# Row maxima by DMA transpose and a second accumulating product, in a two-batch attention and feed-forward kernel

### Which function is being tuned?

```python
def reference(x, ctx_768, Wq, Wk, Wv, Wo, bo, w_gate, w_up, w_down):     # x (16,256,256), ctx (16,256,192), float32
    x = x + xattn(layernorm(x), ctx_768, Wq, Wk, Wv, Wo, bo)
    x = x + ffn(layernorm(x), w_gate, w_up, w_down)
    return x

def xattn(tokens, context, Wq, Wk, Wv, Wo, bo):                          # 16 heads of 16
    Q, K, V = split_heads(tokens @ Wq), split_heads(context @ Wk), split_heads(context @ Wv)
    attn = softmax(einsum('bhnd,bhmd->bhnm', Q, K) * 16 ** -0.5)
    return merge_heads(einsum('bhnm,bhmd->bhnd', attn, V)) @ Wo + bo

def ffn(x, w_gate, w_up, w_down):                                        # weights int32 / 127, hidden 768
    return (silu(x @ (w_gate / 127).T) * (x @ (w_up / 127).T)) @ (w_down / 127).T
```

### Which lines change?

The identity products and ScalarE's copy are gone. For each step SyncE's queue issues one DMA transpose of neg_max (128x256, float16) into one of six tiles max_rows. Each second-score bank is then written by two products: one with q_stack (start), one with max_rows (stop). Pairs run four steps behind instead of three. The copies of batch 0's weighed values move from VectorE to ScalarE, with two banks in turn. The reduction over the whole of the down weights (largest_down, 128x1536 float16) moves from after step 15 to after step 2, and the load of these weights is issued earlier. Batch 1's stacking transfers move from SyncE's queue to those of ScalarE and GpSimd. The way out of batch 0 works tile by tile in two banks, and the run-out has one pair more, in another order.

```diff
-LAG = 3
+LAG = 4
+LARGEST_STEP = 2
...
+            def turn_max(s):
+
+                if s >= MAX_ROWS:
+                    sp.wait_ge(pair_scored, s - MAX_ROWS + 1)
+                sp.wait_ge(reduced_max, 2 * (s + 1))
+                sp.dma_start_transpose(max_rows[s % MAX_ROWS][:],
+                                       neg_max[s % NEG_MAXES][:].rearrange("q h c -> q (h c)")).then_inc(
+                                           max_turned[s % MAX_ROWS], 16)
...
-            stack_keys(1, slice(0, DK), DK + 1, k_stacked[1])
-            stack_queries(1, slice(0, DK), DK + 1, q_stacked[1])
+            for s in range(STEPS):
+                turn_max(s)
...
             rstd_of(1)
+            pool.wait_ge(k_half, 16 * 3)
+            load_weights(range(2, 3), w16, w16_loaded, 16)
...
             for s in range(STEPS):
                 if 0 < s - TAIL <= NT:
                     divide(0, s - TAIL - 1)
-                for n in range(QUADS):
-                    if s == weigh_step(n, NT - 1) + 1:
-                        copy_pv(n)
                 reduce_max(s)
-            largest_down()
+                if s == LARGEST_STEP:
+                    largest_down()
...
-            def copy_max(s):
-
-                act.wait_ge(max_transposed, s + 1)
-                if s >= AUGS:
-                    act.wait_ge(pair_scored, s - AUGS + 1)
-                nc.scalar.activation(q_aug[s % AUGS][:], bank(MAXIMA_BANK)[:, 0:N], ACT.Copy).then_inc(max_copied, 1)
...
-            def transpose_max(s):
...
-                nc.tensor.matmul(bank(MAXIMA_BANK)[:, 0:N], ident16[:], q_stack[b][:, column(b, p), :], start=True, stop=False)
-                pe.wait_ge(reduced_max, 2 * (s + 1))
-                for h in range(NT):
-                    last = nc.tensor.matmul(bank(MAXIMA_BANK)[:, P * h:P * (h + 1)],
-                                            neg_max[s % NEG_MAXES][:, h, :], ident16[:], start=False, stop=(h == NT - 1))
...
             def pair_ready(s):
 
-                pe.wait_ge(max_copied, s + 1)
+                pe.wait_ge(max_turned[s % MAX_ROWS], 16 * (s // MAX_ROWS + 1))
...
+            def score_pair(s, e, k, maxima):
 
                 b, p = divmod(s, PAIRS)
+                query = max_rows[s % MAX_ROWS][half(e)].rearrange("r h q -> r (h q)") if maxima else (
+                    q_stack[b][half(e), column(b, p), :])
                 last = nc.tensor.matmul(bank(SCORE_BANK[s % 2] + e)[:, N * k:N * (k + 1)],
                                         k_stack[b][half(e), column(b, p), P * k:P * (k + 1)],
-                                        q_aug[s % AUGS][half(e), :], start=True, stop=True)
+                                        query, start=not maxima, stop=maxima)
...
+            def scores(s):
+
+                max_ready(s, 0)
+                pair_ready(s - LAG)
+                for h in range(NT):
+                    score_max(s, 0, h)
+                    score_pair(s - LAG, 1, 0, h == NT - 1)
+                for h in range(NT):
+                    score_pair(s - LAG, 0, 0, h == NT - 1)
+                    score_pair(s - LAG, 1, 1, h == NT - 1)
+                max_ready(s, 1)
+                for h in range(NT):
+                    score_pair(s - LAG, 0, 1, h == NT - 1)
+                    score_max(s, 1, h)
...
+            pair_scores(STEPS - 4)
+            project_o(0, 1)
             pair_scores(STEPS - 3)
-            transpose_max(STEPS - 1)
-            project_o(0, 1)
-            pair_scores(STEPS - 2)
-            pair_scores(STEPS - 1)
             for n in range(QUADS, 2 * QUADS):
-                if n == 2 * QUADS - 2:
+                if n == QUADS + 1:
+                    pair_scores(STEPS - 2)
+                if n == 2 * QUADS - 1:
+                    pair_scores(STEPS - 1)
                     count_flags()
```

More of the change, by code:

```diff
@@ L38 @@
 SLOTS = HALF // HD
-AUGS = 4
+MAX_ROWS = 6
 VW = 32
@@ L71, in block_program @@
         ident = sb("ident", [P, P], F32)
-        ident16 = sb("ident16", [P, P], F16)
         power = sb("power", [P, NT], F32)
@@ L91, in block_program @@
         k_stack = per_batch(sb, "k_stack", [P, PAIRS, N], F16)
-        q_aug = [sb(f"q_aug{n}", [P, N], F16) for n in range(AUGS)]
+        max_rows = [sb(f"max_rows{n}", [P, NT, P], F16) for n in range(MAX_ROWS)]
         v_pad = sb("v_pad", [P, TILES, H, VW], F32)
@@ L143, in block_program @@
         SCORE_BANK = (2, 4)
[L144 to L148, removed]
+        PV_BANK = (6, 7, 6, 7, 0, 1, 0, 2)
+        OUT_BANK = ((6, 7), (4, 5))
         FLAG_BANK = 3
-        GU_BANK = (0, 1, 3, 7)
+        GU_BANK = (1, 3, 7, 0)
         Y_BANK = ((6, 2), (4, 5))
@@ L157, in way_out @@
         def way_out(b, t):
-            return bank((FIRST_PROJECTED_BANK, LAST_OUT_BANK)[b][t])[:, 0:DK * P]
+            return bank(OUT_BANK[b][t])[:, 0:DK * P]
         x_loaded, ctx_loaded = per_batch(sem, "x_loaded"), per_batch(sem, "ctx_loaded")
@@ L180, in block_program @@
         scored_max, reduced_max = sem("scored_max"), sem("reduced_max")
-        max_transposed, max_copied = sem("max_transposed"), sem("max_copied")
-        ident16_ready, pool_ready = sem("ident16_ready"), sem("pool_ready")
+        max_turned = [sem(f"max_turned{n}") for n in range(MAX_ROWS)]
+        k_low_stacked = sem("k_low_stacked")
         pair_scored, pair_exp = sem("pair_scored"), sem("pair_exp")
@@ L197, in weigh_step @@
         def weigh_step(n, k):
[L199 to L203, removed]
+            return 2 * n + LAG + 2 + (k if n < QUADS - 1 else 0)
         TAIL = weigh_step(QUADS - 1, NT - 1) + 1
-        OUT_STEP = TAIL + NT
-        PROJECT_STEP = OUT_STEP + 1
         def column(b, p):
@@ L334, in _ @@
             rstd_of(1)
+            pool.wait_ge(k_half, 16 * 3)
+            load_weights(range(2, 3), w16, w16_loaded, 16)
             pool.wait_ge(k_hi, DK + 1)
             second_low(0, k_l, k_h, k_lo)
-            pool.wait_ge(q_stacked[0], 16 * 3)
+            pool.wait_ge(queries_blank, NB)
+            pool.wait_ge(keys_blank, NB)
+            pool.wait_ge(k_lo, DK + 1)
+            place(pool, k_stack[1], k_l[1], 3, k_low_stacked)
             load_weights(range(1), w16, w16_loaded, 16)
@@ L342, in _ @@
             second_low(1, q_l, q_h, q_lo)
-            pool.wait_ge(q_stacked[1], 16 * 3)
-            load_weights(range(1, 3), w16, w16_loaded, 16)
+            for r in (1, 3):
+                place(pool, q_stack[1], q_h[1], r, q_stacked[1])
+            pool.wait_ge(q_lo, DK + 1)
+            place(pool, q_stack[1], q_l[1], 2, q_stacked[1])
+            load_weights(range(1, 2), w16, w16_loaded, 16)
             pool.wait_ge(bo_loaded, 16)
@@ L430, in reduce_max @@
                 elif s >= NEG_MAXES:
-                    dve.wait_ge(max_transposed, s - NEG_MAXES + 1)
+                    turned = s - NEG_MAXES
+                    dve.wait_ge(max_turned[turned % MAX_ROWS], 16 * (turned // MAX_ROWS + 1))
                 for e in range(2):
@@ L436, in reduce_max @@
                                             negate=True).then_inc(reduced_max, 1)
-            def copy_pv(n):
-                dve.wait_ge(pv_ready, n + 1)
-                nc.vector.tensor_copy(o_t[0][:, n, :], bank(PV_BANK[n])[:, 0:N]).then_inc(pv_copied, 1)
             def copy_last_pv():
@@ L463, in divide @@
                 n = NT * b + t
-                heads = bank(FIRST_OUT_BANK if b == 0 else LAST_OUT_BANK[t]).rearrange("p (h c) -> p h c", h=H)
+                heads = bank(OUT_BANK[b][t]).rearrange("p (h c) -> p h c", h=H)
                 dve.wait_ge(back_ready, n + 1)
@@ L472, in xt_low_second @@
                 tile_low(xt_h[b], xt_l[b], b, t, xt2_hi, xt2_lo)
[L474 to L477, removed]
             def residual_attn(b, t):
@@ L543, in _ @@
             count_flags()
-            first_xt_low_second()
+            for t in range(NT):
+                xt_low_second(0, t)
             copy_last_pv()
@@ L626, in copy_pv @@
                 act.wait_ge(pv_ready, n + 1)
-                nc.scalar.activation(o_t[1][:, n - QUADS, :], bank(PV_BANK[n])[:, 0:N], ACT.Copy).then_inc(pv_copied, 1)
+                b, g = divmod(n, QUADS)
+                nc.scalar.activation(o_t[b][:, g, :], bank(PV_BANK[n])[:, 0:N], ACT.Copy).then_inc(pv_copied, 1)
             def tile_high(hi, b, t, ready, done):
@@ L657, in _ @@
             nc.scalar.activation(table_out[:], eps[:], ACT.Exp)
-            nc.scalar.activation(ident16[:], ident[:], ACT.Copy).then_inc(ident16_ready, 1)
             copy_xt(0)
@@ L672, in _ @@
             first_v_copy()
[L674 to L689, removed]
-            exp_pair(STEPS - 1)
[L691 to L695, removed]
+            act.wait_ge(queries_blank, NB)
+            act.wait_ge(k_hi, DK + 1)
+            for r in (1, 2):
+                place(act, k_stack[1], k_h[1], r, k_stacked[1])
+            second_q_whole()
+            for t in reversed(range(NT)):
+                second_v_copy(t)
```

(114 more changed lines are left out.)

### What does the profiler show before the change?

One profiled execution on the slowest core, in us unless ns is written; L12 is line 12 of the kernel. 1 busy time (PEld: TensorE's weight loads), 2 busy tenths in 40 slices (PEclk: granted clock), 3 DMA queues, 4 the chain that ended last, 5 costly groups with the idle time before them and its releaser, 6 DMA issues.

```text
span 73.0 us, 1558 instructions; the slowest of 8 cores (72.2 to 73.0 us)
## 1 busy us (share of the span) xinstructions
PE 65.8 (90%) x579; PEld 43.6 (60%) x579; DVE 49.3 (67%) x113; ACT 41.1 (56%) x82; POOL 31.4 (43%) x42
## 2 busy tenths in 40 slices
PE   0999898999999899999999899999999999999800
PEld 0999555756553343434544555548888888889400
DVE  4525707527859978989899999724769782596720
ACT  0530223275548998788687988668392562476200
POOL 5953500306670009999999990300054716000000
PEclk9999999999999999999999999999999999999998
DMA  0899973633546920299200000000000000040040
GB/s 0 160 229 237 229 241 125 179 108 108 210 20 78 258 89 0 40 174 186 43 0 4 0 9 0 0 0 0 0 9 0 0 0 0 0 144 0 0 146 15
DMA packets 5944, 5.56 MB, mean 76 GB/s; under 512 B 560, under 2 KB 5168, under 8 KB 5936
## 3 DMA queue, kind: packets, MB, share of 16 engines
q1 hardware_dynamic: 3600, 3.28, 16.1%
q0 software_dynamic: 1328, 1.18, 11.9%
q10 hardware_dynamic: 1008, 0.98, 5.4%
HBM read 4.52 MB, written 0.52 MB: 69 GB/s over the span
## 4 chain that ended last, share of the span: by engine, by line
PE 70%; DVE 12%; DMA 6%; ACT 3%; issue 3%; POOL 1%; DVEq 0%; ACTq 0%
PE banks L940 15%; PE banks L869 11%; PE banks L792 8%; DMA x<-in_x 6%; DVE neg_max L434 5%; PE banks L910 5%; PE banks L954 5%; PE banks L737 4%; PE banks L806 4%; PE banks L772 3%; PE banks L750 3%; PE banks L827 2%; PE banks L809 2%; PE banks L755 2%; PE banks L726 2%
## 5 line engine op out<-in xcount | busy, mean ns | idle before, releaser
L434 DVE TENSOR_REDUCE neg_max<-banks 128x2 f16<-128x512 f32 x32 | 20.6, 690 | 4.4 <-PE banks L792 4.2
L621 ACT ACTIVATE probs<-banks 128x1024 f32<-128x1024 f32 x16 | 16.2, 1019 | 0.7 <-PE banks L827 0.7
L792 PE MATMUL banks<-k_stack,q_stack 64*128 64x256 f16 x64 | 10.7, 274 | 0.9 <-DVE neg_max L434 0.6
L827 PE MATMUL banks<-q_aug,k_stack 64*128 64x256 f16 x64 | 10.3, 274 | 0.0
L940 PE MATMUL banks<-xt_h,w 128*128 128x256 f16 x48 | 9.2, 273 | 0.2 <-ACT o_t L627 0.2
L940 PE MATMUL banks<-xt_l,w 128*128 128x256 f16 x48 | 9.2, 273 | 0.0
L869 PE MATMUL banks<-probs,v_pad 128*32 128x256 f32 x128 | 8.9, 386 | 0.0
L792 PEld LDWEIGHTS banks<-k_stack,q_stack 64*128 64x128 f16 x64 | 3.6, 94 | 8.5 <-DVE neg_max L434 7.2
L615 ACT ACTIVATE q_aug<-banks 128x256 f16<-128x256 f32 x16 | 6.1, 384 | 4.4 <-PE banks L809 4.3
L366 POOL TENSOR_TENSOR probs<-probs 128x256 f16<-128x256 f32 x6 | 3.9, 669 | 9.4 <-ACT probs L650 9.4
L646 ACT ACTIVATE probs<-banks 128x256 f32<-128x256 f32 x12 | 4.6, 384 | 5.3 <-PE banks L940 4.4
(11 more groups left out here) (88 smaller groups left out, 109.2 us busy)
## 6 DMA issues: line engine op xcount, KB each, us to landing
x<-in_x SPq DMA_DIRECT2D x2, 256.0 KB, 5.5
w<-in_wg POOLq DMA_DIRECT2D x1, 384.0 KB, 7.4
w<-in_wu POOLq DMA_DIRECT2D x1, 384.0 KB, 6.1
w<-in_wd POOLq DMA_DIRECT2D x1, 384.0 KB, 8.9
out<-x SPq DMA_DIRECT2D x3, 128.0 KB, 1.8
ctx_f<-in_ctx_t ACTq DMA_DIRECT2D x2, 128.0 KB, 6.2
wq_f<-in_wq SPq DMA_DIRECT2D x1, 256.0 KB, 5.9
wv_f<-in_wv SPq DMA_DIRECT2D x1, 256.0 KB, 9.5
```

Of the source, the lines that this page charges most:

```text
L434: nc.vector.tensor_reduce(neg_max[s % NEG_MAXES][:, :, HALF * e], bank(MAX_BANK[e]).rearrange("q (h k) -> q h k", h=NT), AXX, ALU.max, neg ...
L621: nc.scalar.activation(probs[b][:, p].rearrange("k e j q -> k e (j q)"), banks[:, first:first + 2, :], ACT.Exp).then_inc(pair_exp, 1)
L792: last = nc.tensor.matmul(bank(MAX_BANK[e])[:, N * h:N * (h + 1)], q_stack[b][half(e), column(b, p), P * h:P * (h + 1)], k_stack[b][half(e ...
L827: last = nc.tensor.matmul(bank(SCORE_BANK[s % 2] + e)[:, N * k:N * (k + 1)], k_stack[b][half(e), column(b, p), P * k:P * (k + 1)], q_aug[s ...
```

### What were the times without the change?

| what | value |
|---|---|
| time, median of 3 runs | 75.07 us (74.87 to 75.39) |
| the profiled execution | 74.94 us, its slowest core spans 73.0 us |
| PE (TensorE matmul) busy | 65.8 us, 90% of the span |
| DVE (VectorE) / ACT (ScalarE) / POOL (GpSimd) busy | 49.3 / 41.1 / 31.4 us |
| chain that ended last, by engine | PE 70%, DVE 12%, DMA 6%, ACT 3% |
| the 32 reductions of maxima | start between 15.8 and 40.9 us |
| first product of the feed-forward part | starts at 48.95 us |

### Faster or slower?

Run time went up by 10.7%.

The kernel after took 83.09 us (median of 4, 82.97 to 83.69) against 75.14 us (74.87 to 75.39) for the kernel before on the same chip: ratio 1.1075, 95% interval 1.1008 to 1.1142. It is slower by 8 us, far above the range of the prediction.

A forecast was written before the change was run, and what follows sets the result against it. The prediction took TensorE and VectorE as nearly balanced in the attention steps, with VectorE the limit after the change. Steps -1.8, down-weight reduction +0.5 and run-out +0.6 us summed to -0.7 us: 74.4 us, range 72.6 to 76.8.

The forecast's parts named there:

- Steps of about 1.38 to 1.42 us: Attention steps: down from 1.54 us, VectorE the limit, now without copies; 0.14 us in some 13 steps, -1.8 us.
- The reduction of the down weights: Added on the path: some 2 us of VectorE, partly in idle time, waiting for a load of 6.4 us; +0.5 us.
- The transposes land perhaps 2.1 us or more after their issue: Transposes of the maxima in the attention steps: land like small transfers, covered twice by four steps of lag; no cost.
- The run-out: After the steps: one pair more and four doubled, 1.2 us more TensorE less 0.3, partly beside other waits; +0.6 us.
- The strongest rival: Late load stalls VectorE about 2 us after step 2, or slow transposes set the pace; 76.5 us; slower by over 1%: 0.32.

### Why was the prediction wrong?

The main cause of the 8 us: while the weights are loaded, the DMA transposes of the maxima of the first steps land 6 to 10 us after their issue instead of 2.3, later than four steps of lag allow, and TensorE stops and then runs at half clock. Without the transposes the kernel took 78.5 us (lowest 77.16) instead of 83.09, which is 2.5 to 3.8 instead of 8.0 us over the kernel before beside it. With the transposes kept and the weight loads held back they landed in a median of 2.4 us, and the steps were as fast as forecast. The second cause is the load and reduction of the down weights moved ahead of step 3, which stop the same steps and hide behind the first: put into the kernel before alone they made it 4.3 us slower (78.97 against 74.71 us); in the kernel after, moving the reduction back alone gained nothing clear of the spread (83.68 us, 81.83 to 85.47); with the transposes gone, it gained some 1.6 to 2.9 us (from 2.5 to 3.8 us over the kernel before beside it down to 0.9 us, at 76.03 us).

Point by point:

- "Steps of about 1.38 to 1.42 us, with VectorE as the limit, -1.8 us": right in mechanism and near in size. Where nothing was late, steps took 1.33 us instead of 1.54. With no transposes and the reduction late, the median core went from step 4 to step 15 in 39.6 - 23.1 = 16.5 us, against 40.0 - 22.4 = 17.6 us, so -1.1 us, with a wait and a stretch at half clock included on some cores. Doubling the products of half height did not slow the steps.
- "The reduction of the down weights, +0.5 us": mis-sized. Its length, 1.75 us, was foreseen at some 2 us, but the load landed at 21.95 us, so VectorE idled 2.3 us first, and TensorE's clock fell to 0.5 near the end of the gap. With the early load that it needs it measured +4.3 us in the kernel before. I had put this down as a rival with 2 us and no price for the clock.
- "The transposes land perhaps 2.1 us or more after their issue, as small transfers do; four steps of lag cover twice that": this is the step that failed, and the sum had nothing for it. The 2.1 us came from transfers issued before the first weight load. The transposes of the first steps were issued beside the early load and took 5.9 to 9.9 us. The lag gave them about what the forecast said, twice 2.1 us, and no more: TensorE stood idle for the maxima of step 3 from 4.3 us after the issue of their transpose, and for those of step 8, in the kernel with the loads held back, from 3.7 us after it. That is less than four steps of 1.4 us, since the transpose is issued at the end of a step and the product that needs it stands at the start of one. The answer was open to reading in the trace before: there the 128 KB transfer of q_l, issued at 21.80 us beside a weight load (19.01 to 26.42 us), took 5.6 us, and that row stood in the same view as the 2.1:

```profile
q_stack<-q_l SPq DMA_DIRECT2D x1, 128.0 KB, 5.6
```

- "The run-out, +0.6 us": right in kind, a little small. From the end of the last reduction to the first product of the feed-forward part it was 57.30 - 48.94 = 8.36 us after and 48.95 - 41.56 = 7.39 us before: +1.0 us. The eight half-height products of a pair take 0.54 us of TensorE for each of four pairs, where each of the three pairs before had four, in about 0.3 us, and the exponential of the last pair, 1.03 us, now stands on the chain, since its scores come behind most of the values.
- Taken together, the steps and the run-out were forecast at -1.2 us. With the transposes and the early reduction both taken away the kernel was 0.9 us slower than the kernel before (76.03 against 75.17 us), not faster. Besides the two differences above, the early load held back a stacking transfer of q_l that step 4 waits for: from step 0 to step 4 the median core took 7.5 us, against 6.9 us before and 6.3 us with the transposes kept and the loads held back. The forecast had nothing for this.
- The strongest rival, 76.5 us, named both mechanisms but joined them by "or". They happened together, and on the slowest core the second gap was paid twice: once as the wait, and once as steps of 2.4 instead of 1.33 us at half clock.

The Trainium skill, page "TensorE: Matmul & The Clock Gate", section "Loop structure matters more than you think", warns that a long wait for DMA between products lets the array's clock drop to half. The trace agrees: the granted clock was 1.00 up to the gap of 3.8 us that began at 20.8 us, and 0.54 on average from 24 to 26 us, just behind it.

### What carries over to other kernels?

A DMA put between two engines inside a loop has to be priced by the landing time of transfers that run beside the same traffic, not by the shortest landing in the trace; if bulk loads must run during the loop, the lag must cover the loaded latency (here 6 to 10 us, not 2.3), counted from the issue to the first product that waits, or the hand-over stays on an engine. When two suspects can stop the same steps, undoing one can show nothing (83.68 us with the reduction moved back) or a part (78.5 us without the transposes); only undoing both showed what the two cost together (76.03 us). A gap on TensorE has to be priced with the stretch at half clock behind it: in the kernel after, the two steps behind a gap of 2.6 us took 2.4 us each instead of 1.33.

### What did the runs show that I had not expected?

- Weight loads of 384 KB beside the transposes slow them threefold to fourfold. The 16 transposes bring few bytes but many packets: 10,169 packets and 6.62 MB in all, against 5,561 and 5.56 MB in the kernel without them, and the 4,608 more are all under 512 B (5,168 such packets against 560). No run tells whether the small packets are what makes them slow.
- Issuing a transpose keeps SyncE's queue for 1.17 us, against 0.6 us for a plain transfer, and up to 3.1 us in some cases. At 1.33 us a step that leaves it almost no room to catch up.
- The loaded latency differs much between cores of one execution: the transpose of step 3 took between 5.6 and 11.8 us on the eight cores with the reduction late. With eight cores and the slowest one as metric, the worst case is what is paid.
- With the loads held back the transposes of steps 3, 8 and 9 were still slow on all eight cores (step 8: 3.8 to 4.8 us), where those of steps 5 to 7 took 2.3 to 2.4. The trace shows what runs beside them: one packet of 16 KB on the queue that the profile calls q8 instruction, which takes 0.9 to 2.2 us. Of the transposes of steps 0 to 9 in that kernel, the 28 with such a packet under way took 2.6 to 4.8 us and the 52 without one 2.3 to 2.7. That they go together is shown; that the packet is the cause is not, as no run moved it.
